# Nine stages in three blocks, a new opening of the selective scan, and no products whose results nobody reads

## The chip, the cores and the metric

The kernel runs on the 8 NeuronCores of one Trainium2 chip. Each core computes one batch element, with the same program and the same weights, and no core waits for another. The metric is the device time of the slowest core in microseconds (us). An engine is called by the profile's name: PE is TensorE (PEld its weight loads), DVE VectorE, ACT ScalarE, POOL GpSimd, SP the queue of SyncE, which issues the DMAs.

## The reference, cut to what matters

A tower over 8 sequences of 375 frames with 64 channels. Each of the nine stages reads the hidden state of 367 frames by 128 channels, most through a layernorm, and adds its result to it:

```
h = tokenize(x)                      # convolution of 9 taps, normed by window, tanh, relu
h = h + phazor_attention(ln(h))      # 8 heads, complex decaying states, a scan over time
h = h + expert_choice(ln(h))         # 16 experts, each takes its best frames
h = h + layernorm(selective_scan(ln(h)))
h = h + top_two(ln(h))               # 8 experts, with a layernorm of each expert's output
h = h + full_attention(ln(h))
h = h + wave_ffn(ln(h))              # 64 waves, sines and cosines by table index
h = h + window_attention(ln(h))
h = h + top_two(ln(h))               # 8 experts
```

The selective scan: `u, z = ln(h) @ W_in`; `u` passes a causal convolution of 4 taps in each of its 256 channels and a silu; from the result come a time step (`dt = softplus(...)`), rows B and C of 32 states, and the recurrence `s = exp(dt*A)*s + dt*u*B`, `y = sum(s*C)`, for every channel and state.

## The kernel before

The hidden state stays on chip as a tile of 128 channels by 367 frames (`hidden`). Each stage is a function that allocates its tiles and semaphores (`Stage`, L64), opens a block with a program for each engine (`ctx.enter_context(nc.Block())`), and closes it. At the end of a block all engines meet: each drains, counts up one semaphore, and goes on when POOL, which has counted them, releases it. Every stage's DVE program ends with a wait for its own last addition, so nothing passes the block's end before `hidden` is written. Behind the block `Stage.end` (L71 to L74) has POOL clear each of the stage's semaphores with an instruction of its own (L73), and POOL's work of the next stage comes behind these. The last stage, `store`, is a block with the output DMA alone.

In nearly all stages work begins with `LayerNorm` (L368): PE centres the tile (L383), ACT squares it (L405), PE takes the mean with products of one column (L388), ACT takes the root (L407), DVE inverts it (L417), PE spreads it over the partitions (L395), and DVE multiplies (L420, `normed`). ACT's program begins with a root of a constant (L403), so that the table of the root is loaded ahead.

`keep_clock` (L360 to L365) is a loop of products of the identity with `centre` into a spare bank; nobody reads it. It is called with 23 in `tokenize`, with 2 at three places of each layernorm (`IN_NORM`), with 4 at the end of six stages (`AT_END`), with 2 ahead of the layernorm behind the scan (`post`), and with 12 and 2 at the end of the first `top_two` (`IN_TAIL`): 117 products, which the profile shows as 234 matmuls, since a float32 product is two of them.

`tokenize` also has POOL build the first table of turning factors; the next stage's POOL program goes on with it (L165, then L112 and L113), makes a part of the second table, adds the odd columns and then starts its steps, of which there are 64 (`driven`, L775). ACT makes products for the same tables, and DVE makes eight tiles `u` from PE's values (L547, L892) before step 0.

In `selective_scan` (L1149) the opening is a chain across three engines. PE projects (L1190), ACT copies `u` (L1258), DVE convolves both halves with a first tap and three more (L1315, L1318), ACT takes the silu (L1262), PE makes the row of `dt` (L1195) and the rows of B and C (L1202). ACT takes the size, its exponential and a logarithm (L1267, L1271, L1273), DVE the linear part (L1329), then copies the rows of B and splits them in three bfloat16 parts (L1333, L985 to L993), and builds `dt` in eight operations (L1338 to L1351). POOL splits the rows of C. Then the loop over 32 states: POOL multiplies with B (`h`, L1299), ACT takes the decays (L1284, L1285), DVE scans (L1373) and multiplies with C (L1365), PE sums.

Loads of later stages are queued on SP inside earlier stages; those of the last `top_two` in `full_attention`, whose POOL program clears `wave_pick` (L1716).

Of the kernel before, what the change touches and what calls it, by code (L numbers as in the profile page):

```python
# [63 lines left out]
class Stage:  # L64


    def __init__(self, nc, ctx, name):
        self.nc, self.ctx, self.name, self.sems = nc, ctx, name, []
        ctx.callback(self.end)
# [9 lines left out]
    def sem(self, name):  # L79
        self.sems.append(self.nc.alloc_semaphore(f"{self.name}_{name}"))  # L80
        return self.sems[-1]

# [106 lines left out]
def tokenize(nc, g, early):  # L189
    lam = float(np.float32(1.0 / (1.0 + 1e-7)))  # L190
    eps = 1e-7
    with ExitStack() as ctx:
        s = Stage(nc, ctx, "tok")
# [15 lines left out]
        block = ctx.enter_context(nc.Block())  # L209
# [15 lines left out]
        def _(pool):  # L225
# [13 lines left out]
            for n in LEVELS:  # L239
                done(tables.level(n, done))  # L240
            tables.carries()
# [3 lines left out]
            first.odd_sums()  # L245

        @block.tensor
        def _(pe):
# [14 lines left out]
            keep_clock(nc, g, 23)  # L263
# [27 lines left out]
        def _(dve):  # L291
# [62 lines left out]
            dve.wait_ge(norm.ready, 1)  # L354


SPARE_BANK = 3
IN_NORM, AT_END, IN_TAIL = 2, 4, 12


def keep_clock(nc, g, products):


    for _ in range(products):
        nc.tensor.matmul(g.ps[:, SPARE_BANK, 0:DIM], g.ident[:, :], g.centre[:, :], start=True, stop=True)  # L365


class LayerNorm:  # L368
# [4 lines left out]
    def __init__(self, nc, g, s, src, dst, name="ln"):  # L373
        self.nc, self.g, self.src, self.dst = nc, g, src, dst
        self.squares, self.std = s.sb(name + "_squares", [DIM, PADDED]), s.sb(name + "_std", [DIM, CHUNKS])
        self.root_first = s.sb(name + "_root_first", [DIM, 1])
# [4 lines left out]
    def tensor(self, pe):  # L381
# [3 lines left out]
        keep_clock(nc, g, IN_NORM)  # L385
# [5 lines left out]
        keep_clock(nc, g, IN_NORM)  # L391
# [6 lines left out]
        keep_clock(nc, g, IN_NORM)  # L398

    def scalar(self, act):  # L400
        nc, g = self.nc, self.g

        nc.scalar.activation(self.root_first[:, :], g.eps5[:, :], ACT.Sqrt)  # L403
# [33 lines left out]
def phazor_attention(nc, g, later_loads):  # L437
# [37 lines left out]
    with ExitStack() as ctx:  # L475
        s = Stage(nc, ctx, "phz")
# [25 lines left out]
        block = ctx.enter_context(nc.Block())  # L502
# [19 lines left out]
        def _(pe):  # L522

# [151 lines left out]
            keep_clock(nc, g, AT_END)  # L675

        @block.scalar
        def _(act):
# [49 lines left out]
            read_k(0)  # L728
            act.wait_ge(pads_set, 1)
# [145 lines left out]
        def _(dve):  # L875
# [104 lines left out]
            dve.wait_ge(added, 1)  # L980
# [23 lines left out]
def expert_choice(nc, g, loads):  # L1004
# [7 lines left out]
    with ExitStack() as ctx:  # L1012
        s = Stage(nc, ctx, "moe0")
# [16 lines left out]
        block = ctx.enter_context(nc.Block())  # L1030

        @block.sync
        def _(sp):

            dma_loads(sp, g, loads)
# [3 lines left out]

# [4 lines left out]
        def _(pe):  # L1044
            norm.tensor(pe)
# [42 lines left out]
            keep_clock(nc, g, AT_END)  # L1088
# [14 lines left out]
        def _(dve):  # L1103
            done = Steps(dve, step)
# [42 lines left out]
            dve.wait_ge(added, 1)  # L1147


def selective_scan(nc, g):  # L1150

    parts, states, conv = 2, 32, 4
    DECAY_BANKS, Y_BANKS, B_BANK, C_BANK, DT_BANK, OUT_BANK = (0, 2), (4, 5), 6, 7, 6, 7
    RING = 3
    with ExitStack() as ctx:
        s = Stage(nc, ctx, "ssm")
# [7 lines left out]
        bc_mid = [s.sb(f"bc_mid{n}", [96, FRAMES], BF16) for n in range(2)]  # L1164
        bc_rest = [s.sb(f"bc_rest{n}", [96, FRAMES]) for n in range(2)]
        d_a = [g.ps[:, bank:bank + 2, :].rearrange("p b c -> p (b c)")[:, 0:parts * FRAMES] for bank in DECAY_BANKS]
# [7 lines left out]
        (proj_ready, proj_read, step, conv_done, silu_done, w_ready, x_ready, dt_row_read, dt_row_ready, astep,  # L1174
         sizes_ready, dt_ready, parts_ready, c_copied, c_step, c_left, c_parts_ready, lane_b, lane_c, b_copied,
         driven, decays_ready, starts_set, scanned, products_ready, summed, skipped, y_ready, out_ready, copied,
         shifted, added) = (s.sem(n) for n in (
             "proj_ready", "proj_read", "step", "conv_done", "silu_done", "w_ready", "x_ready", "dt_row_read",
             "dt_row_ready", "astep", "sizes_ready", "dt_ready", "parts_ready", "c_copied", "c_step", "c_left",
             "c_parts_ready", "lane_b", "lane_c", "b_copied", "driven", "decays_ready", "starts_set", "scanned",  # L1180
             "products_ready", "summed", "skipped", "y_ready", "out_ready", "copied", "shifted", "added"))
# [1188 lines left out]
```

## Time and profile before

| | us |
|---|---|
| median of 3 runs | 655.18 (653.75 to 677.88) |
| the profiled execution | 655.55 |
| its slowest core, core 1, first to last instruction | 653.8 |
| the other cores | 640.5 to 649.4 |

| stage (core 1) | from, to us | PE busy | DVE busy | granted clock |
|---|---|---|---|---|
| phazor attention | 26.3 to 247.3 | 190.25 | 195.56 | 0.98 |
| expert choice | 247.3 to 283 | 33.11 | 20.12 | 0.91 |
| opening of the scan | 283 to 314 | 16.73 | 20.69 | 0.65 |
| its loop | 314 to 397 | 68.16 | 79.39 | 0.78 |
| first top two | 405 to 463.2 | 56.45 | 39.98 | 0.94 |
| full attention | 463.2 to 509.3 | 42.05 | 17.66 | 0.81 |
| waves | 509.3 to 583.2 | 49.84 | 57.72 | 0.55 |
| window attention | 583.2 to 600.1 | 13.75 | 5.48 | 0.85 |
| last top two | 600.1 to 651 | 49.10 | 12.39 | 1.00 |

The granted clock is TensorE's, as a share of its full 2.4 GHz; 0.50 is 1.2 GHz. A stage ends with DVE's addition into `hidden`. The time that the profile gives lies 1.75 us above the slowest core's span.

### The profile page before, as it was taken

How to read it: one execution, taken by the hardware profiler on the slowest of the kernel's cores; microseconds unless marked ns; L12 is line 12 of the kernel's file. 1: busy time of each engine (PE TensorE's matmuls, PEld its weight loads, DVE VectorE, ACT ScalarE, POOL GpSimd, SP SyncE). 2: the span in 40 equal slices, each digit the busy share in tenths (PEclk: the TensorE clock that was granted, in tenths of full speed). 3: DMA queues.
4: the chain of work that ended last, by engine and by line, in shares of the span. 5: the costliest groups of instructions: out<-in, count | busy, mean ns of one | idle time of the engine just before them, and what ended most of it. 6: DMA issues, size and time to landing. Idle time of an engine off the chain costs nothing. (4 is left out here: it accounts for less than half of the span.)

```text
span 653.8 us, 11371 instructions; the slowest of 8 cores (640.5 to 653.8 us)
## 1 busy us (share of the span) xinstructions
PE 545.5 (83%) x4164; PEld 321.1 (49%) x4164; DVE 469.3 (72%) x896; ACT 310.6 (48%) x722; POOL 257.2 (39%) x288
## 2 busy tenths in 40 slices
PE   6868989899999778984588889999899377787997
PEld 4534445544554445551244437788644311146786
DVE  6548999999999975647999993578551799803312
ACT  4460874654740004234656651533214499954542
POOL 4697899988875612002666650111300000000000
PEclk9779999999999999885588888899968755568999
DMA  6002200010010005700000000000420000000000
GB/s 132 18 12 64 81 14 14 1 26 3 1 25 2 2 2 165 248 0 0 1 0 1 1 1 2 1 1 1 156 104 1 0 2 1 1 1 1 1 1 12
DMA packets 12968, 17.89 MB, mean 27 GB/s; under 512 B 6417, under 2 KB 11506, under 8 KB 12146
## 3 DMA queue, kind: packets, MB, share of 16 engines
q1 hardware_dynamic: 12914, 17.18, 9.0%
q8 instruction: 33, 0.54, 0.3%
q14 instruction: 21, 0.17, 0.1%
HBM read 15.48 MB, written 0.19 MB: 24 GB/s over the span
## 5 line engine op out<-in xcount | busy, mean ns | idle before, releaser
L775 POOL TENSOR_TENSOR phz_driven<-phz_u,phz_drive 128x736 f32<-128x736 f32 x64 | 103.4, 1618 | 22.6 <-PE ps L559 20.0
L575 PE MATMUL ps<-phz_back,ident 64*64 64x184 f32 x1024 | 54.8, 327 | 15.1 <-DVE phz_z L935 14.8
L559 PE MATMUL ps<-phz_driven,ident 64*64 64x184 f32 x1024 | 58.0, 340 | 10.6 <-POOL phz_driven L775 8.1
L896 DVE TENSOR_TENSOR_SCAN ps<-phz_decays,ps 128x400 f32<-128x400 f32 x64 | 63.7, 995 | 2.8 <-DVE ps L919 0.2
L1299 POOL TENSOR_TENSOR ssm_h<-ssm_u,ssm_b_lane 128x734 f32<-128x734 f32 x32 | 51.7, 1616 | 30.9 <-ACT ssm_b_lane L1279 25.6
L1954 PE MATMUL ps<-wave_wav,wave_pick 128*32 128x367 f32 x256 | 42.8, 819 | 22.5 <-ACT wave_wav L1977 22.5
L910 DVE TENSOR_TENSOR phz_back<-ps,phz_turn 128x736 f32<-128x736 f32 x64 | 59.2, 924 | 2.2
L547 PE MATMUL ps<-normed,phz_v_lanes 128*128 128x367 f32 x128 | 56.2, 526 | 3.5 <-DVE phz_u L892 3.4
L559 PEld LDWEIGHTS ps<-phz_driven,ident 64*64 64x64 f32 x1024 | 34.8, 134 | 46.0 <-POOL phz_driven L775 24.4
L176 ACT ACTIVATE phz_prod<-phz_turn,phz_starts 128x46 f32<-128x46 f32 x224 | 52.2, 331 | 6.1 <-POOL phz_turn L113 6.1
L1373 DVE TENSOR_TENSOR_SCAN ssm_h<-ps,ssm_h 128x734 f32<-128x734 f32 x32 | 53.7, 1679 | 1.6 <-POOL ssm_h L1299 1.1
L1232 PE MATMUL ps<-ssm_hc,ident 128*128 128x367 f32 x128 | 54.5, 559 | 0.0
L575 PEld LDWEIGHTS ps<-phz_back,ident 64*64 64x64 f32 x1024 | 36.0, 133 | 31.3 <-DVE phz_back L910 23.0
L1459 PEld LDWEIGHTS ps<-moe_w,moe_hid 128*128 128x128 f32 x384 | 45.8, 194 | 3.5 <-issue 0.6
L1459 PE MATMUL ps<-moe_w,moe_hid 128*128 128x128 f32 x384 | 45.8, 277 | 0.0
L2059 POOL MEMSET win_mask<- 128x256 f32 x1 | 0.3, 311 | 115.1 <-issue 115.1
L1449 PE MATMUL ps<-normed,moe_w 128*128 128x367 f32 x128 | 44.2, 490 | 0.5 <-DVE normed L420 0.5
L1504 ACT ACTIVATE moe_hid<-ps,moe_b 128x367 f32<-128x367 f32 x64 | 33.6, 564 | 19.9 <-PE ps L1449 19.1
L892 DVE SCALAR_TENSOR_TENSOR phz_u<-ps,phz_vb,phz_k_rep 128x367 f32<-128x367 f32 x64 | 37.8, 592 | 5.1 <-PE ps L547 4.8
L1954 PEld LDWEIGHTS ps<-wave_wav,wave_pick 128*32 128x32 f32 x256 | 9.6, 159 | 54.6 <-ACT wave_wav L1977 32.2
L365 PE MATMUL ps<-centre,ident 128*128 128x128 f32 x234 | 36.1, 297 | 0.0
L365 PEld LDWEIGHTS ps<-centre,ident 128*128 128x128 f32 x234 | 33.2, 209 | 5.1 <-issue 3.4
(442 smaller groups left out, 1012.8 us busy)
## 6 DMA issues: line engine op xcount, KB each, us to landing
moe_w<-in_moe_w SPq DMA_DIRECT2D x4, 2048.0 KB
moe_w<-in_moe_w SPq DMA_DIRECT2D x2, 1024.0 KB, 6.5
phz_drive<-phz_drive SPq DMA_DIRECT2D x16, 92.0 KB, 2.2
phz_wk<-in_wk_w SPq DMA_DIRECT2D x1, 512.0 KB
phz_wq<-in_wq_w SPq DMA_DIRECT2D x1, 512.0 KB
moe_gamma<-in_moe_gamma SPq DMA_DIRECT2D x1, 512.0 KB
moe_b<-in_moe_b SPq DMA_DIRECT2D x1, 512.0 KB
tok_w<-in_tok_kernel SPq DMA_DIRECT2D x1, 256.0 KB, 3.6
```

Source lines behind the costliest of these rows:

```text
L176: ins = self.nc.scalar.activation(self.in_block(self.prod[c], p)[:, :, tile, :], self.in_block(self.turn, p)[:, :, tile, :], ACT.Copy, sca ...
L365: nc.tensor.matmul(g.ps[:, SPARE_BANK, 0:DIM], g.ident[:, :], g.centre[:, :], start=True, stop=True)
L547: nc.tensor.matmul(g.ps[:, v_bank(n), 0:FRAMES], g.v_lanes[h % 2][:, t, :], g.normed[:, 0:FRAMES], start=True, stop=True).then_inc(v_fille ...
L559: ins = nc.tensor.matmul(rows_of_blocks()[to * HALF:(to + 1) * HALF, x, :, :, TERMS:].rearrange("p a k c -> p k a c"), g.ident[rows, rows] ...
L575: ins = nc.tensor.matmul(out[to * HALF:(to + 1) * HALF, :].rearrange("p (a c) -> p a c", c=SPAN), g.ident[rows, rows], back[n % 2][rows, x ...
L775: nc.gpsimd.tensor_tensor(driven[n % 2][:, :, :, :], u[h % 2][:, :, c * SPAN:(c + 1) * SPAN].unsqueeze(1).broadcast_to(shape), g.drive_tab ...
L896: nc.vector.tensor_tensor_scan(g.ps[:, STATE_BANK, 0:2 * SCANNED], decays[n // SPANS % 2][:, :, :, :].rearrange("p t k c -> p (t k c)"), b ...
L910: tt(back[n % 2][:, :, :, :, :].rearrange("p x a k (m q) -> p (x a) k m q", q=STRIDE), blocks, turns, ALU.mult).then_inc(turned, 1)
L1232: ins = nc.tensor.matmul(g.ps[:, Y_BANKS[k], 0:FRAMES], g.ident[:, :], hc[st % RING][:, k, :], start=(st == 0), stop=(st == states - 1))
L1373: nc.vector.tensor_tensor_scan(flat, d_a[st % sides], flat, 0.0, ALU.mult, ALU.add).then_inc(scanned, 1)
L1459: ins = nc.tensor.matmul(out, hid[e % 2][:, k, c * DIM:(c + 1) * DIM], w.w2[:, e, k, :], start=(k == 0), stop=(k == inner - 1))
L1954: ins = nc.tensor.matmul(g.ps[group * rows:(group + 1) * rows, SUM_BANK, 0:FRAMES], g.wave_pick[:, part, n * rows:(n + 1) * rows], wav[b % ...
```

## The change

Three edits are made together.

First, the nine stages and the store open only three blocks (`Chapter`): tokenize, phazor attention and expert choice; the scan and the first `top_two`; the rest and the store. Inside a chapter an engine waits, at the start of a stage, for one semaphore of the stage before (`last_added`; for the second stage that is tokenize's `normed`) where it touches what that stage used; ACT doesn't wait, nor POOL in phazor attention. A chapter's end clears the semaphores of all its stages. The tile of the early root is shared. The loads of the last `top_two` now wait until POOL has cleared `wave_pick`.

Second, `keep_clock` and all its calls are gone.

Third, the opening of the scan: PE does the convolution of the second half, as four products with diagonal matrices (`taps`, made by DVE from the identity); ACT copies the rows of B, POOL splits them and those of C in place with four operations each; the early exponential takes one column; the exponential and sign of A move behind the logarithm; the first product with B is DVE's.

```diff
+class Chapter:
+    def __init__(self, nc, ctx):
+        self.stages, self.last_added = [], None
+        ctx.callback(self.end)
+        self.block = ctx.enter_context(nc.Block())
+    def end(self):
+        for stage in self.stages:
+            stage.end()
+    def wait_for_stage_before(self, eng):
+        if self.last_added is not None:
+            eng.wait_ge(self.last_added, 1)
...
-            keep_clock(nc, g, 23)
...
-        keep_clock(nc, g, IN_NORM)
             pe.wait_ge(self.squared, 2)
...
+def parts_in_place(eng, done, parts, rows, rest):
+    done(eng.tensor_copy(parts[:, :], rows[:, :]))
+    done(eng.tensor_tensor(rest[:, :], rows[:, :], parts[:, :], ALU.subtract))
+    done(eng.tensor_copy(parts[0:64, :], rest[0:64, :]))
+    return eng.tensor_tensor(parts[0:32, :], rest[0:32, :], parts[0:32, :], ALU.subtract)
...
+            pe.wait_ge(taps_ready, 1)
+            pe.wait_ge(proj_read, 2)
+            for lag in range(conv):
+                ins = nc.tensor.matmul(g.ps[:, CONV_BANK, lag:FRAMES], taps[:, lag, :], u[:, 1, 0:FRAMES - lag],
+                                       start=(lag == 0), stop=(lag == conv - 1))
+            ins.then_inc(conv_summed, 1)
...
-            for k in range(parts):
-                act.wait_ge(conv_done, k + 1)
-                nc.scalar.activation(uc[:, k, :], uc[:, k, :], ACT.Silu).then_inc(silu_done, 1)
-            done(nc.scalar.activation(a_neg[:, :, :], g.ssm_a_log[:, :, :], ACT.Exp))
+            act.wait_ge(conv_done, 1)
+            nc.scalar.activation(uc[:, 0, :], uc[:, 0, :], ACT.Silu).then_inc(silu_done, 1)
+            act.wait_ge(conv_summed, 1)
+            nc.scalar.activation(uc[:, 1, :], g.ps[:, CONV_BANK, 0:FRAMES], ACT.Silu, bias=conv_b[:, 1:2]
+                                 ).then_inc(silu_done, 1)
+            nc.scalar.activation(exp_first[:, :], g.ones[:, 0:1], ACT.Exp)
...
+            act.wait_ge(x_ready, 1)
+            nc.scalar.copy(bc_rows[0][:, :], g.ps[0:96, 0, 0:FRAMES]).then_inc(b_rows_copied, 1)
             nc.scalar.activation(lnw[:, :, :], small[:, :, :], ACT.Ln, bias=g.ones[:, 0:1]).then_inc(sizes_ready, 1)
             act.wait_ge(x_ready, 2)
             nc.scalar.copy(bc_rows[1][:, :], g.ps[0:96, 1, 0:FRAMES]).then_inc(c_copied, 1)
+            done(nc.scalar.activation(a_neg[:, :, :], g.ssm_a_log[:, :, :], ACT.Exp))
+            done(nc.scalar.mul(a_neg[:, :, :], a_neg[:, :, :], -1.0))
...
-            for st in range(states):
+            for st in range(1, states):
                 pool.wait_ge(b_copied, st + 1)
...
+            dve.wait_ge(dt_ready, 2)
+            dve.wait_ge(b_copied, 1)
+            nc.vector.tensor_tensor(h[0][:, :, :], u[:, :, :],
+                                    b_lane[0][:, :].unsqueeze(1).broadcast_to([DIM, parts, FRAMES]), ALU.mult
+                                    ).then_inc(first_driven, 1)
...
+            sp.wait_ge(g.pick_cleared, 1)
             dma_loads(sp, g, g.moe3_loads)
...
+        with ExitStack() as rest:
+            g.chapter = Chapter(nc, rest)
+            full_attention(nc, g)
+            wave_ffn(nc, g)
+            window_attention(nc, g)
+            top_two(nc, g, "moe3", False)
+            store(nc, g)
```

## Rows read from the trace of the kernel before

**Rows 1.** Spans of the cores and their mean granted clock.
```profile
core 1: 653.8 us, clock 0.864
core 2: 643.1 us, clock 0.910
```
**Rows 2.** Products that nobody reads, all of them: durations ns, first and last start.
```profile
L365 PE MATMUL ps<-centre,ident x234: 270/275/561, 12.6 to 605.1; 128*128 128x128 f32 x117
```
**Rows 3.** Semaphore clears behind the last top two (651 to 654 us) and behind tokenize.
```profile
L73 POOLq EVENT_SEMAPHORE_RANGE_CLEAR  x30: 44/44/44, 651.4 to 653.4; - x30
...
L73 POOLq EVENT_SEMAPHORE_RANGE_CLEAR  x29: 44/44/48, 26.8 to 29.1; - x29
```
**Rows 4.** Timeline from window attention into the last top two: start, duration, idle before.
```profile
599.55 0.54 DVE L2134 TENSOR_TENSOR hidden<-hidden,ps 128x367 f32<-128x367 f32 x1 [3.80 <-PE ps L2096]
600.67 1.28 ACT L403 ACT_TABLE_LOAD   x1 [2.38 <-PEq L2042]
600.71 0.85 PE L383 MATMUL ps<-hidden,centre 128*128 128x367 f32 x2 [0.30 <-PEq L2042]
602.08 0.46 ACT L405 ACTIVATE moe_ln_squares<-ps 128x367 f32<-128x367 f32 x1
602.59 0.83 PE L388 MATMUL ps<-mean_mat,moe_ln_squares 128*128 128x1 f32 x6 [0.58 <-ACT moe_ln_squares L405]
603.98 0.93 PE L395 MATMUL ps<-ident,moe_ln_std 128*128 128x128 f32 x6
605.63 2.71 PE L1449 MATMUL ps<-normed,moe_w 128*128 128x367 f32 x8 [0.27 <-DVE normed L420]
```
**Rows 5.** Timeline of the end of tokenize and the start of phazor attention.
```profile
21.91 1.44 PE L388 MATMUL ps<-mean_mat,tok_ln_squares 128*128 128x1 f32 x6 [0.55 <-ACT tok_ln_squares L405]
24.20 1.49 PE L395 MATMUL ps<-ident,tok_ln_std 128*128 128x128 f32 x6
25.73 0.54 DVE L420 TENSOR_TENSOR normed<-normed,ps 128x367 f32<-128x367 f32 x1 [1.87 <-PE ps L395]
26.84 1.56 PE L531 MATMUL ps<-normed,phz_wk 128*128 128x367 f32 x2 [0.30 <-PEq L192]
29.24 3.12 POOL L165 TENSOR_TENSOR phz_prod<-phz_turn,phz_starts 128x368 f32<-128x368 f32 x4 [5.48 <-issue]
33.94 1.22 DVE L892 SCALAR_TENSOR_TENSOR phz_u<-ps,phz_vb,phz_k_rep 128x367 f32<-128x367 f32 x2 [0.36 <-PE ps L547]
38.19 1.61 POOL L775 TENSOR_TENSOR phz_driven<-phz_u,phz_drive 128x736 f32<-128x736 f32 x1
```
**Rows 6.** Timeline of the opening of the scan.
```profile
290.71 0.48 ACT L1258 ACTIVATE ssm_u<-ps 128x367 f32<-128x367 f32 x1 [0.21 <-PE ps L1190]
295.23 0.51 ACT L1262 ACTIVATE ssm_uc<-ssm_uc 128x367 f32<-128x367 f32 x1 [1.48 <-DVE ssm_uc L1318]
297.18 4.82 PE L1202 MATMUL ps<-ssm_uc,ssm_w_bc 128*96 128x367 f32 x8
299.94 0.52 DVE L1333 COPY ssm_bc_rows<-ps 96x367 f32<-96x367 f32 x1
303.28 1.12 DVE L1338 TENSOR_SCALAR ssm_diff<-ssm_small 128x734 f32<-128x734 f32 x1
311.52 1.60 POOL L1299 TENSOR_TENSOR ssm_h<-ssm_u,ssm_b_lane 128x734 f32<-128x734 f32 x1 [5.27 <-DVE ssm_u L1351]
314.05 1.69 DVE L1373 TENSOR_TENSOR_SCAN ssm_h<-ps,ssm_h 128x734 f32<-128x734 f32 x1 [0.43 <-ACT ps L1285]
```
**Rows 7.** Stretches with the busy time of each engine and PE's granted clock.
```profile
292.00:294.50 2.50, 0.89 (x3) 0.34 (x2) 2.40 (x5) 1.73 (x4) 0.00 (x0) 0.81 0.00 0
294.50:298.00 3.50, 2.62 (x5) 1.28 (x5) 0.85 (x3) 2.56 (x4) 0.00 (x0) 0.51 0.00 0
592.50:595.00 2.50, 0.20 (x2) 0.05 (x1) 2.36 (x9) 2.31 (x7) 0.00 (x0) 0.99 0.00 0
595.00:598.40 3.40, 3.40 (x16) 3.40 (x17) 0.72 (x3) 1.13 (x4) 0.00 (x0) 0.50 0.00 0
```

More of the change, by code:

```diff
@@ L64, with __init__ @@
 class Stage:
-    def __init__(self, nc, ctx, name):
+    def __init__(self, nc, ctx, name, chapter=None):
         self.nc, self.ctx, self.name, self.sems = nc, ctx, name, []
-        ctx.callback(self.end)
+        if chapter is None:
+            ctx.callback(self.end)
+        else:
+            chapter.stages.append(self)
     def end(self):
@@ L244, in _ @@
             done(first.odd_products())
-            first.odd_sums()
+            done(first.odd_sums())
         @block.tensor
@@ L353, in _ @@
             norm.vector(dve)
-            dve.wait_ge(norm.ready, 1)
+        g.chapter.last_added = norm.ready
 SPARE_BANK = 3
[L358 to L365, printed above, removed]
 class LayerNorm:
@@ L501, in phazor_attention @@
         crossed = (crossed_even, crossed_odd)
-        block = ctx.enter_context(nc.Block())
+        block = g.chapter.block
         @block.sync
@@ L522, in _ @@
         def _(pe):
+            g.chapter.wait_for_stage_before(pe)
             def fill_k(h):
@@ L1307, in _ @@
             nc.vector.tensor_copy(pick[:, :], g.ssm_pick[:, :])
+            for lag in range(conv):
+                ins = nc.vector.tensor_scalar(taps[:, lag, :], g.ident[:, :], g.ssm_conv_w[:, 1, conv - 1 - lag:conv - lag], None,
+                                              ALU.mult)
+            ins.then_inc(taps_ready, 1)
             norm.vector(dve)
@@ L1929, in wave_ffn @@
              "step", "copied", "projected", "silu", "added"))
-        block = ctx.enter_context(nc.Block())
+        block = g.chapter.block
         def wave_of(m, b):
@@ L2053, in window_attention @@
              "normal", "turned", "turn_copied", "out_ready", "added"))
-        block = ctx.enter_context(nc.Block())
+        block = g.chapter.block
         w = g.win_w
@@ L2168, in audio_tower @@
             (g.pick_rows[:, :], "pick_rows"), (g.moe0_b2[:, :], "moe0_b2"), (g.moe0_w2[:, :, :], "moe0_w2"))]
+        opening = ExitStack()
+        g.chapter = Chapter(nc, opening)
         with ExitStack() as first:
@@ L2269, in audio_tower @@
         loads.append((g.win_w[:, :, :], g.d["win_w"], g.win_loaded))
-        expert_choice(nc, g, loads)
-        selective_scan(nc, g)
-        top_two(nc, g, "moe1", True)
-        full_attention(nc, g)
-        wave_ffn(nc, g)
-        window_attention(nc, g)
-        top_two(nc, g, "moe3", False)
-        store(nc, g)
+        with opening:
+            expert_choice(nc, g, loads)
+        with ExitStack() as middle:
+            g.chapter = Chapter(nc, middle)
+            selective_scan(nc, g)
+            top_two(nc, g, "moe1", True)
+        with ExitStack() as rest:
[5 more added lines that the diff above has]
+            store(nc, g)
 def kernel(**inputs):
```

177 lines of the change are left out of this document (96 added, 81 removed).

## The prediction

> **What bounds the kernel now.** I read the cores first [rows 1]. Core 1 is the slowest; its mean granted clock is 0.864 where core 2 has 0.910, and it ends 10.7 us later. The sum is made on core 1, against the profiled execution's 655.55 us (span 653.8 and 1.75 around it), which stands 0.4 us over the median of 655.18.
>
> Then the stages, as the table of time and profile has them. No engine bounds the kernel as a whole. Phazor attention is DVE's (195.56 busy of 221 us), so is the scan's loop (79.39 of 83); the last top two is PE's (49.10 of 50.9), the waves ACT's and DVE's. Between them lie chains in which three engines wait for each other: nine layernorms, the opening of the scan, the ends of the stages. All three edits fall on these chains, so nearly everything they take away or add counts in full.
>
> Third, the timeline at a stage's end [rows 4]. `hidden` is written at 600.09. The next stage's first PE product starts at 600.71 and ACT's table load at 600.67; the squares wait for that load, until 602.08. From there to the next stage's first product (605.63) all is a chain through PE, ACT and DVE.
>
> Fourth, the products that nobody reads: 234 of 270 to 561 ns [rows 2]. They lie in PE's waiting time, so their own time costs next to nothing, and taking them out gives next to nothing. What they may hold up is the clock.
>
> **The ends of the blocks.** Seven of nine joints lose their meeting of all engines. A wait for one semaphore costs 0.1 us or less, as between the squares' end at 602.54 and L388 at 602.59 [rows 4]. At the joint to the last top two the first product then starts at about 600.2, and with the root's table already loaded (ACT has been idle for 2.38 us [rows 4]) the squares at 601.05 and not 602.08: 1.0 us. The joint from the waves to window attention has the same load, 1.0; at the one from full attention to the waves DVE's preparations come before the norm and leave 0.6. Those into expert choice and the first top two have no load on them: 0.5 each. The store starts 0.4 earlier. Where blocks stay apart (into the scan, into full attention) I take 0.2 together. Sum: 4.2 us.
>
> **Phazor's opening.** POOL ends its tokenize work at about 23.8 and starts again at 29.24, after 5.48 us [rows 5]: it waits for the meeting, then clears 29 semaphores, 26.8 to 29.1 [rows 3]. It then works without a gap into step 0, at 38.19. With no meeting this run of work begins 5.4 us earlier. What is late next: the eighth tile `u`, done at 35.16 [rows 5], which would come at 34.7 with PE 0.45 us earlier, and ACT's odd columns, about as late. So step 0 starts at about 34.8 and the gain is 3.4 us. Bounds: 1 us, if ACT's products for later tables hold POOL again, and 5.
>
> **The scan's opening.** Before, the second silu starts at 295.23 and the first scan at 314.05 [rows 6]. PE's convolution starts when the projection is done, at about 292, and its four products (eight matmuls) take as long as the projection's eight, some 3 us: the silu stays where it is. The early exponential costs what that of A did. Then DVE no longer copies and splits the rows of B, which is 299.94 to 303.28 [rows 6], 3.3 us; ACT's copy of these rows stands ahead of the logarithm, which DVE has not reached by then. POOL's splits run beside DVE and may slow it a little. Behind `dt` the old order paid POOL's product (1.60) and a table load beside it before the scan, 311.52 to 314.05 [rows 6], 2.5 us; the new one pays 0.95 for DVE's product, the table being loaded ahead. The exponential of A and its sign lie beside DVE's chain, the four `taps` beside the norm's wait for the squares. DVE takes linear part and difference back to back, which saves some 0.4. In all 5.3 us. If the clock is at half in this opening, projection and convolution take 0.60 us a matmul, as L1202 does [rows 6], in place of the 0.34 of L1449 [rows 4], and the gain falls to about 2.
>
> **The clears.** This is what the change adds without saying so. A chapter clears the semaphores of all its stages at its end. Behind the last block stand those of full attention (28), waves (21), window (21) and top two (30), 100 clears. The 30 of today run from 651.4 to 653.4 beside the output DMA, 0.071 us each [rows 3]; the store then was a block of its own behind them. Now it is in the chapter, and the clears come after it, with nothing beside them: 7.1 us, if the time counts them, as the span does, which goes to the last instruction of any kind. By the 29 clears of tokenize, 0.082 each, it would be 8.2; the lower bound is 0, if they are outside the time. The two other chapter ends clear 90 and 82, 6.4 and 5.9 us, while POOL is not yet needed: the scan asks it for the rows of B 16 us later; full attention needs its cleared tiles some 8 us after its start, and gets them at about 7.6. The loads of the last top two start 11 us later than now, and still have over 100.
>
> **The clock.** The trace has no layernorm without the idle products, so this is bounded by its nearest rows. Where PE did 0.20 us of work in 2.5, the clock was at half in the following stretch, 595 to 598.4; where it did 0.89 in 2.5, again, 294.5 to 298 [rows 7]. A layernorm without idle products has about 2.6 us of PE work in the 5.5 from `hidden` to the next stage [rows 4], and 0.83 of it is products of one column. That is between these and the dense stages, nearer to the quiet side. A norm at half clock is priced by tokenize's: L388 takes 1.44 and not 0.83, L395 1.49 and not 0.93 [rows 4, 5]; with 0.3 for L383 that is 1.5 us a norm. A stage start at half clock is priced by L1202 against L1449, 0.60 and 0.34 a matmul: of 3.4 us, as long as the stretch from 595 lasted, 1.5 are lost where PE leads. Bounds: 0; and all of eight norms (12) with seven starts (10.5), or starts twice as long, over 30. I take half of the eight norms, 6.0, and six in ten of the seven starts (phazor, expert choice, scan, both top twos, full and window attention), 6.3: 12.3 us, nearer to the middle than to an end since the dense work on either side will cover part of the norms.
>
> **Sum:** 655.55 - 4.2 - 3.4 - 5.3 + 7.1 + 12.3 = 662.1. I predict 662 us, 1% slower, with 656 to 668 for this case.
>
> **The rivals.** (a) The clock holds through most norms. Then 655.55 - 12.9 + 7.1 = 649.8, or 653 with a few stretches at half. For it: 2.6 us of work in 5.5 is far more than the 0.20 in 2.5. Against: it was 0.89 in 2.5 once, and the clock fell. The Trainium skill, "TensorE: Matmul & The Clock Gate", Part 1, says that the ramp penalty is under 1% of a typical kernel's span; by that the clock would add at most 6.5 us and the sum be 656 or less. The trace speaks against it: on core 1 the waves and half of full attention run at half clock.
> (b) The clock falls in every norm, and the stages behind start at half for two such stretches where their own work is too thin to bring it back (window attention, full attention, the scan's opening). Norms 12, starts 13: 655.55 - 12.9 + 7.1 + 25 = 675; this case spans 668 to 678, and is slower than before by over 2%. It decides where the clock costs more than 18.5 us. For it: in the norm, PE waits for ACT and DVE at each step, and goes on waiting when all get faster.
> (c) The clears behind the store are not in the time, or run beside something: 662 - 7 = 655.
> (d) Core 1's extra loss goes away: it ran at 0.81 of the clock in parts of expert choice, scan and top two, where core 2 did not, and trails it by 10.7 us [rows 1]. With less PE work that may not come: 662 - 9 = 653. Against: the dense stages in which it began are unchanged.
> (e) The shorter ends bring nothing because PE's warm start, not the meeting, set them; that is within the 4.2.
>
> **How the numbers follow.** Chances: forecast 0.47, (a) 0.18, (b) 0.17, (c) 0.10, (d) 0.08. A change of 2% (642 to 668) is about what a measurement of this kernel tells from none. Faster by more needs (a) with (c) or (d): 0.04. Slower by more is (b) and the forecast's upper edge: 0.19. Within: 0.77. The range, 649 to 671, takes in (c), (d) and most of (a), and leaves out the far part of (b) and the near end of (a), about 0.2.
>
> **What would show it.** The clears: 100 of them after the output DMA's landing, with the span ending 7 us behind it. The clock: 0.50 in stretches at norms, L388 at 1.4 and L395 at 1.5 us; if they stay at 0.83 and 0.93 it is (a). Phazor: L165 right behind L113 at about 24, step 0 near 35. The scan: from the second copy of `u` to the first scan in 18.0 us where it was 23.3 [rows 6]; if over 20.5, the cold convolution ate it. Joints: 0.1 us from `hidden` to L383, and no table load between. Wrong would be a kernel whose stage lengths from `hidden` to `hidden` don't change by these terms, or whose last instruction follows the DMA at once.

## The result: 2.9% slower, and the profile after

The changed kernel takes 671.9 us (median of four runs, 670.7 to 673.2) where the kernel before takes 653.8 and 655.2 beside it: a ratio of 1.029, 95% interval 1.023 to 1.035. Some executions of these kernels come out slower because the cores of one die show a lower granted clock; they count in the medians of times, not in the ratios. The prediction said 662 us and a range of 649 to 671. Repeated on another chip, where no core of the profiled run was at 0.81, the ratio was 1.025 (1.015 to 1.035). So the changed kernel is slower; the first comparison puts it over 2%, the repeat leaves that open. The time lies outside the range, by a little.

The cores come first again, as in [rows 1]. The profiled run has 671.26 us.

```profile
core 2: 662.3 us, clock 0.854
core 3: 658.7 us, clock 0.861
...
core 5: 666.7 us, clock 0.823
core 6: 669.4 us, clock 0.827
```

Six cores (0, 1 and 4 to 7) showed 0.81 of the clock for 122 to 125 us between 262 and 425, as cores 0 and 1 did before, for 137 and 138 us; core 1 ends 4.7 us behind core 3, the other five 8 to 11. The stages below are therefore read on core 3, which had none of it, and the table has medians over the 8 cores. In the column of the changed kernel it has the repeat, in which no core was at 0.81. A stage goes from the end of DVE's addition into `hidden` to the end of the next. The other columns are the experiments below, each a kernel of its own: the kernel before without idle products; the changed kernel with range clears; the same with all idle products, with those of the norms alone, and with those of the stages' ends alone (all in us):

| stretch | before | changed, repeat | before, no idle products | range clears | and all idle products | and the norms' only | and the ends' only |
|---|---|---|---|---|---|---|---|
| start to phazor's end | 246.5 | 244.9 | 248.8 | 245.4 | 242.9 | 243.8 | 245.2 |
| expert choice | 32.7 | 34.3 | 34.7 | 34.3 | 32.3 | 32.3 | 33.0 |
| scan, to its first scan | 30.6 | 29.7 | 31.8 | 29.7 | 27.4 | 27.1 | 30.1 |
| scan, the rest | 89.6 | 89.2 | 90.0 | 88.9 | 88.9 | 88.9 | 88.9 |
| first top two | 55.1 | 59.1 | 59.5 | 59.1 | 54.6 | 55.2 | 57.7 |
| full attention | 43.4 | 49.4 | 49.3 | 49.3 | 44.4 | 46.6 | 45.1 |
| waves | 74.6 | 73.3 | 75.2 | 73.3 | 73.3 | 73.3 | 73.5 |
| window attention | 15.3 | 17.4 | 19.1 | 17.4 | 16.5 | 17.8 | 17.0 |
| last top two | 50.8 | 52.5 | 52.8 | 52.6 | 49.9 | 49.9 | 51.3 |
| from there to the start of the last instruction | 2.8 | 9.9 | 3.3 | 3.2 | 3.3 | 3.4 | 3.2 |
| whole, to the start of the last instruction | 642.9 | 659.3 | 664.0 | 652.9 | 633.8 | 639.0 | 645.3 |

Each line is a median of its own, so a column does not add up exactly. At phazor's end the 8 cores of the kernel before lie 5 us apart (244.3 to 249.4), so a difference of a microsecond in the first line says little.

**The joint** to the last top two answers [rows 4] (timeline, core 3: start, duration, idle before):

```profile
595.61 0.54 DVE L2181 TENSOR_TENSOR hidden<-hidden,ps 128x367 f32<-128x367 f32 x1 [2.18 <-PE ps L2143]
...
596.20 0.89 PE L394 MATMUL ps<-hidden,centre 128*128 128x367 f32 x2 [0.63 <-DVE hidden L2181]
...
597.12 0.48 ACT L413 ACTIVATE moe_ln_squares<-ps 128x367 f32<-128x367 f32 x1 [0.97 <-PE ps L394]
...
597.65 0.83 PE L398 MATMUL ps<-mean_mat,moe_ln_squares 128*128 128x1 f32 x6 [0.56 <-ACT moe_ln_squares L413]
...
599.04 1.65 PE L404 MATMUL ps<-ident,moe_ln_std 128*128 128x128 f32 x6 [0.56 <-DVE moe_ln_std L425]
600.72 0.54 DVE L428 TENSOR_TENSOR normed<-normed,ps 128x367 f32<-128x367 f32 x1 [1.74 <-PE ps L404]
...
601.41 4.69 PE L1491 MATMUL ps<-normed,moe_w 128*128 128x367 f32 x8 [0.72 <-DVE normed L428]
```

The joint does what was forecast: the product follows `hidden` after 0.05 us and the squares start 0.97 behind it, where they started 1.99 behind. Then it is given back: L404 takes 1.65 us for the 0.93 of L395, and the first eight products 4.69 for 2.71. They do the same work at half clock. That this is for want of the idle products within the norm is shown below, by the kernel with those alone.

**Full attention** lost most. Its start on core 3 (first products, then the windows of this stretch in the changed kernel and in the kernel with all idle products; columns: length, then PE, PE's weight loads, DVE, ACT and POOL busy, granted clock, DMA):

```profile
456.61 1.56 PE L394 MATMUL ps<-hidden,centre 128*128 128x367 f32 x2 [1.19 <-PEq L2324]
...
458.74 1.44 PE L398 MATMUL ps<-mean_mat,att_ln_squares 128*128 128x1 f32 x6 [0.57 <-ACT att_ln_squares L413]
...
460.74 1.65 PE L404 MATMUL ps<-ident,att_ln_std 128*128 128x128 f32 x6 [0.56 <-DVE att_ln_std L425]
462.38 0.74 POOL L1753 MEMSET att_va<- 128x768 f32 x1 [17.53 <-issue]
...
463.11 1.62 PE L1830 MATMUL ps<-normed,att_wq 128*128 128x384 f32 x2 [0.72 <-DVE normed L428]
```
```profile
456.00:468.60 12.60, 10.14 (x24) 5.84 (x24) 2.06 (x6) 2.78 (x6) 4.98 (x4) 0.50 0.01 1
```
```profile
445.40:453.00 7.60, 6.87 (x36) 4.79 (x36) 2.06 (x6) 2.11 (x6) 4.97 (x4) 1.00 0.13 24
```

From `hidden` to the end of the projections it is 12.6 us at 0.50, and 7.6 at 1.00 in the other kernel. The row of POOL stands behind the 82 clears (456.5 to 462.3), which hold it until 462.38. Nothing waits for it there. Either kernel also runs a later part of this stage at half clock (core 3: 475.7 to 489.4 in the changed kernel; with all idle products the half clock only begins at 456.2, and lasts to 473.2). What the start lost is not won back later.

**The end** answers [rows 3] (all clears behind the output, core 6):

```profile
L76 POOLq EVENT_SEMAPHORE_RANGE_CLEAR  x100: 44/44/44, 662.0 to 669.4; - x100
```

**The scan's opening** answers [rows 6] (timeline, core 3):

```profile
284.42 4.46 PE L1211 MATMUL ps<-normed,ssm_w_in 128*128 128x367 f32 x8 [0.72 <-DVE normed L428]
...
291.39 0.57 ACT L1288 ACTIVATE ssm_uc<-ps,ssm_cols 128x367 f32<-128x367 f32 x1 [1.12 <-PE ps L1217]
...
299.70 1.48 DVE L1386 SCALAR_TENSOR_TENSOR ssm_lnw<-ssm_diff,ssm_lnw 128x734 f32<-128x734 f32 x1
...
301.21 1.09 DVE L1387 TENSOR_TENSOR ssm_lnw<-ssm_lnw,ssm_h 128x734 f32<-128x734 f32 x1
...
304.98 3.05 DVE L1395 TENSOR_TENSOR ssm_h<-ssm_u,ssm_b_lane 128x734 f32<-128x734 f32 x1
...
305.64 3.84 POOL L1336 TENSOR_TENSOR ssm_h<-ssm_u,ssm_b_lane 128x734 f32<-128x734 f32 x2
...
308.06 1.69 DVE L1414 TENSOR_TENSOR_SCAN ssm_h<-ps,ssm_h 128x734 f32<-128x734 f32 x1
```

Two things eat the gain. The projection is at half clock (4.46 us, where core 3 took 2.71 before); the convolution behind it is not. And DVE's instructions stretch beside POOL's splits, 1.09 to 1.48 us, above all the first product with B, 3.05 us where the forecast had 0.95. It ends 0.8 us behind the end of POOL's first product (305.64 and 1.60). From the second copy of `u` to the first scan it is 20.8 us on core 3, where the forecast had 18.0 (23.6 on this core before). With the clock up (products back, below) it is still 20.4, so this part of the miss is not the clock's.

**Phazor's opening** answers [rows 5] (core 3):

```profile
22.71 3.12 POOL L185 TENSOR_TENSOR phz_prod<-phz_turn,phz_starts 128x368 f32<-128x368 f32 x4 [0.26 <-POOL phz_turn L133]
...
22.95 1.65 PE L404 MATMUL ps<-ident,tok_ln_std 128*128 128x128 f32 x6 [0.56 <-DVE tok_ln_std L425]
...
33.75 0.60 DVE L901 SCALAR_TENSOR_TENSOR phz_u<-ps,phz_vb,phz_k_rep 128x367 f32<-128x367 f32 x1 [0.23 <-PE ps L556]
34.43 1.60 POOL L784 TENSOR_TENSOR phz_driven<-phz_u,phz_drive 128x736 f32<-128x736 f32 x1 [1.56 <-DVE phz_u L901]
```

POOL goes on without the pause of 5.48 us, and step 0 then waits 1.56 us for the eighth `u`: the tiles are paced by PE at half clock. How much depends on the clock in tokenize's norm. In the kernel before, L395 took 0.93 or 0.94 us there on cores 0, 3 and 4, whose step 0 starts at 35.3 to 35.4, and 1.49 on the other five, where it starts at 36.5 to 38.8. The prediction worked from core 1, one of the five. In the changed kernel L404 takes 1.65 on all eight.

### The profile page after: what moved, and what is told of

Same layout as the page of the kernel before. It is cut to its first block and busy times, and to the rows that moved or that the text cites. A ratio compares the mean times of both kernels' runs of the same rounds, so it can differ in the third digit from the quotient of the medians.

```text
span 669.4 us, 10841 instructions; the slowest of 8 cores (658.7 to 669.4 us)
## 1 busy us (share of the span) xinstructions
PE 535.4 (80%) x3938; PEld 302.5 (45%) x3938; DVE 466.3 (70%) x887; ACT 311.5 (47%) x725; POOL 262.0 (39%) x291
## 5 line engine op out<-in xcount | busy, mean ns | idle before, releaser
L784 POOL TENSOR_TENSOR phz_driven<-phz_u,phz_drive 128x736 f32<-128x736 f32 x64 | 103.4, 1618 | 25.5 <-PE ps L568 20.4
L919 DVE TENSOR_TENSOR phz_back<-ps,phz_turn 128x736 f32<-128x736 f32 x64 | 59.1, 924 | 2.2
L556 PE MATMUL ps<-normed,phz_v_lanes 128*128 128x367 f32 x128 | 57.9, 543 | 3.2 <-DVE phz_u L901 3.0
L1491 PE MATMUL ps<-normed,moe_w 128*128 128x367 f32 x128 | 47.2, 517 | 1.4 <-DVE normed L428 1.4
L1998 PEld LDWEIGHTS ps<-wave_wav,wave_pick 128*32 128x32 f32 x256 | 9.6, 158 | 55.2 <-ACT wave_wav L2020 32.3
L944 DVE TENSOR_TENSOR phz_z<-ps,phz_q_rep 128x368 f32<-128x368 f32 x64 | 33.9, 530 | 0.0
L1259 PEld LDWEIGHTS ps<-ssm_hc,ident 128*128 128x128 f32 x128 | 27.9, 226 | 10.9 <-issue 10.5
```

The lines of the kernel that those rows point to most:

```text
L556: nc.tensor.matmul(g.ps[:, v_bank(n), 0:FRAMES], g.v_lanes[h % 2][:, t, :], g.normed[:, 0:FRAMES], start=True, stop=True).then_inc(v_fille ...
L784: nc.gpsimd.tensor_tensor(driven[n % 2][:, :, :, :], u[h % 2][:, :, c * SPAN:(c + 1) * SPAN].unsqueeze(1).broadcast_to(shape), g.drive_tab ...
L919: tt(back[n % 2][:, :, :, :, :].rearrange("p x a k (m q) -> p (x a) k m q", q=STRIDE), blocks, turns, ALU.mult).then_inc(turned, 1)
L1259: ins = nc.tensor.matmul(g.ps[:, Y_BANKS[k], 0:FRAMES], g.ident[:, :], hc[st % RING][:, k, :], start=(st == 0), stop=(st == states - 1))
L1491: nc.tensor.matmul(g.ps[:, k, 0:FRAMES], w.w1[:, e, k * DIM:(k + 1) * DIM], x[:, 0:FRAMES], start=True, stop=True).then_inc(up_ready, 1)
L1998: ins = nc.tensor.matmul(g.ps[group * rows:(group + 1) * rows, SUM_BANK, 0:FRAMES], g.wave_pick[:, part, n * rows:(n + 1) * rows], wav[b % ...
```

## The experiments

All ratios are to the kernel before on the same chip. The theory now: the idle products held the clock, and the other edits give what was forecast, less a contention of DVE and POOL in the scan's opening. The rivals: POOL comes too late, or the forecast's own split is right. "The cores' median" is that of the last line of the table, from one execution; the same median in other executions of a kernel lies up to 3 us off, in most within 1.5. Cuts in the code are marked with three dots, and where an edit stands at several places one of them is shown.

### All idle products back

```diff
+            keep_clock(nc, g, 23)
...
+        keep_clock(nc, g, IN_NORM)
...
+            keep_clock(nc, g, AT_END)
```

> The changed kernel with all of the idle products back in their old places, so that only three blocks and the new opening of the scan are left of the change. Theory C (the clock): comparing a core of each kernel that runs without the 0.81 limit, the changed kernel loses 4.0 us in the first top two, 5.8 in full attention, some 2 in window attention and 1.7 in the last top two, all of it in norms and first products at 0.50 of the clock. With the products back those stages return to their old lengths or below them by the joint's 0.5 to 1, and the end keeps its 7 us of clears: 17 to 22 us faster than the changed kernel, about 4 us faster than before the change. Rival P (POOL late): the 90 and 82 clears between the blocks hold POOL, and with it the tiles that the scan and full attention wait for; then full attention keeps at least 4 of its 5.8 us here. Rival F (the forecast's own figure): 12 us faster than the changed kernel and some 5 slower than before.

Measured: 644.9 us, ratio 0.990 (0.987 to 0.993). The median of the cores is 639.8 where the changed kernel has 659.3: 19.5 us come back, not 12. (Over all executions that go into the ratios, the cores' median differs by 19.4 here, by 21.0 in the next experiment and by 19.1 between the two kernels with range clears.) Full attention returns to 44.3, with the 82 clears still ahead of POOL's work, so rival P is out. This is the cleanest answer to the prediction: the other two edits together made the kernel faster, clears included, and taking out the idle products cost more than they gave.

### The idle products taken out, alone

```diff
-        keep_clock(nc, g, IN_NORM)
...
-            keep_clock(nc, g, AT_END)
```

> The kernel before without its idle products, nothing else changed. Theory C: the same stretches at half clock as in the changed kernel, 16 to 24 us slower than before, with L388 and L395 at 1.4 and 1.5 us in nearly every norm and full attention longer by 5 to 6 us. Forecast's figure: 12.3 us slower. Rival S (shorter chains): the clock falls in the changed kernel because its joints and the scan's opening are denser in waiting; the old kernel with its longer pauses at the joints then loses at least as much, 24 us or more. If it loses under 8, the idle products were not what the changed kernel lacks.

Measured: 667.2 us, ratio 1.025 (1.023 to 1.027), 15.5 us slower; by the cores' median 21.1 (642.9 to 664.0). The two differ because with the idle products the cores end less alike: before, they end between 639 and 650 us in the runs without 0.81, here between 662.7 and 665.3. The loss lies in the same stages as in the changed kernel, and in the waves and the rest of the scan a little, so it doesn't need shorter joints. It is 1.6 us more than the 19.5, and not the 24 or more of rival S, which is out.

### One clear for a range of semaphores

```diff
-        for sem in self.sems:
-            self.nc.gpsimd.sem_clear(sem)
+        numbers = sorted(sem.num for sem in self.sems)
+        while numbers:
+            first = last = numbers.pop(0)
+            while numbers and numbers[0] == last + 1:
+                last = numbers.pop(0)
+            self.nc.gpsimd.sem_clear(range(first, last + 1))
```

> The changed kernel with each stage's semaphores cleared by one instruction for each run of neighbouring numbers in place of one for each semaphore, so the end has a handful of clears where it has 100. Theory: the clears stand behind the output's landing with nothing beside them, 0.071 us each, and the time counts them: 6.5 to 7 us faster than the changed kernel, all of it after the output DMA; full attention and the scan keep their lengths, since nothing waits for POOL there. Rival P: another 1 us or more comes off the starts of the scan and of full attention. Rival N: the time does not count them, and it stays within 1 us.

Measured: 657.9 us, ratio 1.010 (1.007 to 1.013); by the cores' median 6.4 us faster than the changed kernel. The stretch behind the last `hidden` falls from 9.9 to 3.2 us; the 100 clears are five (core 5):

```profile
L80 POOLq EVENT_SEMAPHORE_RANGE_CLEAR  x5: 88/151/197, 656.0 to 656.6; - x5
```

Full attention stays at 49.3 and the scan's opening at 29.7: at the other block ends the clears cost nothing, as forecast.

### The new opening alone

```diff
+def own(stage, nc, g, *more):
+    with ExitStack() as alone:
+        g.chapter = Chapter(nc, alone)
+        stage(nc, g, *more)
```

> The kernel before with the new opening of the scan alone: every stage has a block of its own and the idle products stand. Forecast: 5.3 us less from the stage's start to the first scan. Theory B (both engines on one memory side): in the changed kernel the difference of 1.05 to 1.48 for each of DVE's instructions beside POOL's splits of C, where they took 0.92, and 3.05 in place of 0.95 for the first product with B, took 3.6 us of those 5.3; with the clock up it gives 1.5 to 3 us here. Theory C alone (it was only the cold projection and convolution) gives 4.5 to 5.3. The time of the kernel falls by as much, 0.2 to 0.8%.

The edit is against the changed kernel, here with all idle products and every stage in a block of its own; the shared tile of the early root and the later loads of the last `top_two` also stay.

Measured: 645.0 us, ratio 0.991 (0.989 to 0.993). The opening takes 27.4 us on all eight cores instead of 30.6, and the loop 74.6 instead of 75.1, 3.7 together. The opening's 3.2 is just above theory B's 1.5 to 3, and short of the 4.5 to 5.3 of the clock alone. DVE's first product with B takes 3.05 us here too, with the clock up, so its length is no matter of the clock; the next kernels test it directly.

### Products back and range clears together

```diff
+            keep_clock(nc, g, AT_END)
...
+            self.nc.gpsimd.sem_clear(range(first, last + 1))
```

> The changed kernel with all idle products back and with the semaphores cleared by the range. If the two losses are independent, their sizes add: 644.9 us of the kernel with the products back, less the 6.8 us by which its end (9.99 us from the last hidden to the last instruction) is longer than the 3.16 of the kernel with range clears: 638 us, a ratio of 0.979 to before. If the clears hid something else (the store's landing, a queue), the gain is under 5 us.

Measured: 638.3 us, ratio 0.984 (0.981 to 0.987), where 638 and 0.979 were expected. The two losses add: the cores' median of 633.8 is 6.0 us below that of the kernel with products back.

### POOL held for DVE's first product

```diff
-            pool.wait_ge(dt_ready, 2)
+            pool.wait_ge(first_driven, 1)
             for st in range(1, states):
```

> As the kernel with products back and range clears, but POOL waits for DVE's first product with B before it starts the second (it waited for the scan's input alone). Theory B (two engines on one memory side): DVE's first product took 3.05 us because POOL's product, 1.60 us, began 0.67 us behind it; with POOL held it takes 1.0 to 1.6 us, the first scan starts at 25.8 to 26.0 us from the stage's start where it started at 27.41, and the loop keeps its 74.6, since the second product is then ready at 27.4 to 27.7, when the first scan ends: 1.0 to 1.6 us faster than the kernel beside it. Rival D: DVE's product is slow by itself (a broadcast operand, two outputs of 768 columns): it stays at 3 us, and the wait only puts the second product off: 0 to 1.5 us slower.

Measured: the opening takes 25.85 us on every core (27.41 before the edit) and the loop 74.75. Of the whole, 638.8 us (0.979 to 0.988) cannot be told from the kernel beside it; the cores' median is 631.1 against 633.8. Timelines of core 0, first the kernel without the wait, then with it:

```profile
297.40 3.05 DVE L1416 TENSOR_TENSOR ssm_h<-ssm_u,ssm_b_lane 128x734 f32<-128x734 f32 x1
...
298.07 3.85 POOL L1357 TENSOR_TENSOR ssm_h<-ssm_u,ssm_b_lane 128x734 f32<-128x734 f32 x2
```
```profile
301.77 1.43 POOL L1015 TENSOR_TENSOR ssm_bc_parts<-ssm_bc_rest,ssm_bc_parts 32x367 bf16<-32x367 f32 x1
...
302.50 1.48 DVE L1416 TENSOR_TENSOR ssm_h<-ssm_u,ssm_b_lane 128x734 f32<-128x734 f32 x1
...
304.07 3.17 POOL L1357 TENSOR_TENSOR ssm_h<-ssm_u,ssm_b_lane 128x734 f32<-128x734 f32 x2 [0.86 <-DVE ssm_h L1416]
```

3.05 becomes 1.48, still beside the last step of POOL's split, which ends at 303.20. Either way DVE's product ends 0.8 us behind an instruction of POOL: behind this step here, behind POOL's first product (298.07 and 1.60) without the wait. Rival D is out.

### DVE's first product reads B from PSUM

```diff
+            nc.tensor.matmul(g.ps[:, CONV_BANK, 0:FRAMES], pick[:, 0:1].broadcast_to([96, DIM]), bc_parts[0][:, :],
+                             start=True, stop=True).then_inc(first_lane, 1)
             lanes_b(0)
...
-            dve.wait_ge(b_copied, 1)
+            dve.wait_ge(first_lane, 1)
             nc.vector.tensor_tensor(h[0][:, :, :], u[:, :, :],
-                                    b_lane[0][:, :].unsqueeze(1)
+                                    g.ps[:, CONV_BANK, 0:FRAMES].unsqueeze(1)
```

> As the kernel with products back and range clears, but DVE's first product reads the row of B where TensorE left it, in PSUM (TensorE writes it once more, to a bank of its own), and not the copy in SBUF; POOL is not held. Theory B: only an instruction of DVE that reads both operands from SBUF is kept waiting by POOL's product; then this one takes 0.9 to 1.1 us while POOL's runs beside it, the first scan starts at 25.3 to 25.6 us where it was 27.41 (25.85 with POOL held), and the loop stays at 74.6 or less. Rival: any work of POOL on SBUF slows it; it takes 1.5 us or more and the first scan starts at 26 or later.

Measured (core 0):

```profile
297.50 1.43 POOL L1015 TENSOR_TENSOR ssm_bc_parts<-ssm_bc_rest,ssm_bc_parts 32x367 bf16<-32x367 f32 x1
...
298.23 0.92 DVE L1419 TENSOR_TENSOR ssm_h<-ssm_u,ps 128x734 f32<-128x734 f32 x1
...
298.90 3.16 POOL L1360 TENSOR_TENSOR ssm_h<-ssm_u,ssm_b_lane 128x734 f32<-128x734 f32 x2
...
299.19 3.26 DVE L1438 TENSOR_TENSOR_SCAN ssm_h<-ps,ssm_h 128x734 f32<-128x734 f32 x2
```

The same product takes 0.92 us with POOL's split beside it for 0.70 us and POOL's product for the last 0.25, and the first scan starts at 25.29 us from the stage's start (median). So what slowed it was the second operand in SBUF while POOL read SBUF. The Trainium skill, "SBUF — State Buffer", section "SBUF: two separate sides", says that VectorE and GpSimd share a pair of ports, taken for a whole instruction, and that an instruction of VectorE with two inputs in SBUF takes part in this only against one of GpSimd that reads SBUF; these three rows, 3.05, 1.48 and 0.92 us, agree. The ratio is 0.977 (0.970 to 0.985), from runs of 633.4, 634.5 and 641.5 us. By the cores' median it is the fastest kernel of the study, 628.4 us; by the ratio it cannot be told from the two kernels above. The intervals of all three lie below 1, but that they are 2% faster than the kernel before is not shown.

### Which idle products matter

The changed kernel with range clears, first with the products of the norms alone, then with those of the ends alone.

```diff
+        keep_clock(nc, g, IN_NORM)
```

> The changed kernel with range clears and the 54 idle products inside the layernorms, without those of tokenize (23) and of the stages' ends (40). Without any the 8 cores' median is 652.9, with all it should be 633. Theory N (the clock falls within a norm and the stage behind it pays): the norms' products alone bring back most of it, 13 us or more, so 640 or less; what stays lost is full attention's start, where the end of the first top two is quiet, up to 5 us. Rival E (the quiet ends set the clock): 6 us or less come back here, and more in the kernel with the ends' products alone. Forecast's split, norms 6.0 and starts 6.3 of 12.3: half comes back.

Measured: 644.1 and 642.7 us; the cores' median is 639.0. So 13.9 of the 19.1 us between 652.9 and 633.8 come back with 54 of the 117 products. Expert choice, the scan's opening and the last top two have their full speed; full attention stays 2.2 longer, window attention 1.3.

```diff
+            keep_clock(nc, g, AT_END)
...
+                keep_clock(nc, g, IN_TAIL)
```

> The changed kernel with range clears and the idle products at the ends of the stages and in the tail of the first top two alone (40), none in the norms and none in tokenize. Theory N: norms and first products stay at half clock, L388 near 1.4 and L395 near 1.5 us; 3 to 7 us come back, nearly all in full attention, 49.3 down to 44 or 45 us. Rival E: 10 us or more come back.

Measured: 653.6 us, ratio 1.007 (1.004 to 1.009); the cores' median is 645.3, so 7.6 us come back, a little more than expected: 4.2 in full attention, 1.4 in the first top two, 1.3 each in expert choice and the last top two. The parts sum to 21.5 and not 19.1, though tokenize's 23 products are in neither: where both would hold the clock, one is enough.

### The changed kernel again

No edit.

> The changed kernel itself, beside the kernel before, on a chip that need not limit its cores to 0.81 of the clock. The first comparison gave a ratio of 1.029, with five cores at 0.81 for some 140 us in the profiled run of the changed kernel. Sum of the experiments: the kernel with range clears (median of its cores 652.9, ratio 1.010) and 6.7 us of clears: median of the cores 659.6, ratio 1.020. If it comes at 1.027 or more without any core at 0.81, the sum lacks a term; if some cores show 0.81, the slowest of them trails the others by about 10 us.

Measured: 668.0 us, ratio 1.025 (1.015 to 1.035), where 1.020 was expected. The profiled run (664.1 us) has no core at 0.81, and the cores' median is 659.3, as summed. In another run, 671.9 us, two cores end at 669 and 670 and the rest between 658 and 662: the 0.81 can cost the slowest core 8 to 10 us in either kernel.

### Three blocks alone

```diff
-        block = ctx.enter_context(nc.Block())
+        block = g.chapter.block
...
-            dve.wait_ge(added, 1)
+        g.chapter.last_added = added
```

The edit is against the kernel before; the opening of the scan stays as it was there.

> Three blocks alone: the old opening of the scan and all idle products. From the other kernels: the kernel with products back, whose cores had a median of 639.8, and the 3.2 us of the scan's opening and 0.45 of its loop: 643.5, against 642.9 before; the joints and phazor's opening give 5 to 6 us, the clears take 7.1. If parts and sum agree within 1 us, the edits are independent with the clock up. Forecast's own terms: joints -4.2, phazor -3.4, clears +7.1, so -0.5.

Measured: 652.1 us, ratio 0.998 (0.994 to 1.002); the cores' median is 643.2, 0.3 above before. So the three blocks alone, with single clears, change nothing that can be measured. By stage, 3.9 us come off before phazor's end, 0.5 each off expert choice and the first top two, 1.3 off the waves, 1.0 off the last top two, and 6.9 are added at the end. Window attention is 1.2 longer, with its clock at half more often.

### Range clears in the kernel before

```diff
+            self.nc.gpsimd.sem_clear(range(first, last + 1))
...
-            self.nc.gpsimd.sem_clear(sem)
```

> The kernel before with range clears and nothing else: how much of phazor's opening was the 29 clears that held POOL from 26.8 to 29.1 us, and how much the meeting of the engines. Theory: POOL's run of work into step 0 begins 2.1 us earlier and step 0 with it (38.2 to 36.1 us; the median of the cores, 40.2, by as much), everything else keeps its length, the end loses 0.3 us at most since its clears lie beside the output DMA: 2 us faster. Rival: POOL then waits for something else (ACT's products, the DMA of the tables), and it gains under 0.5 us.

Measured: 650.4 us, ratio 0.998 (0.994 to 1.001), so no gain is shown where 2 us were expected. Step 0's product starts at 33.7 us where it was 36.7 (medians), and POOL's pause is 2.55 us (core 0) instead of 5.48 (core 1). But 1.8 of this is left at phazor's end and 0.4 at the end of the kernel. From the start of step 0's product to the end of the 64th it is 196.6 us here and 195.1 before (medians), and 195.2 to 196.0 in the kernels with idle products and the early start. Why the steps take longer was not settled.

## Why the prediction was wrong

**The clock** is the step that failed, by its size. The mechanism was as told: norms and starts at half clock. The term was 12.3 us and measured 19.5 (659.3 less 639.8), and 19.1 with range clears. Its two halves missed differently. "I take half of the eight norms, 6.0": from `hidden` to `normed`, the changed kernel's repeat against the kernel with products back (medians), the first top two and full attention pay 2.0 us each, window attention 1.0, tokenize 0.8, the last top two 0.7, expert choice 0.5, the scan 0.4 and the waves nothing, 7.4 in all. A norm wholly at half clock costs 2.0 there, not the 1.5 that the forecast took from tokenize's rows. Behind them stood "six in ten of the seven starts", 6.3 us, and here lies most of the miss: 12 us are left. Each start was priced as one stretch of 3.4 us, 1.5 lost. Behind their norms full attention pays 3.0, the first top two 2.5, the last 2.0, the scan's opening 1.9, expert choice 1.5, and the others 1.3 together. Full attention ran its first 12.6 us at half. Rival (b) had this, "the stages behind start at half for two such stretches", and gave 668 to 678 with 0.17. It deserved more: its argument, that PE goes on waiting when all get faster, fits the last top two. The reading against rival (a), that half of full attention runs at half clock before, is off too: on core 1 it is 17.1 of 46.1 us.

**The Trainium skill's rule**, "TensorE: Matmul & The Clock Gate", Part 1, a ramp penalty under 1% of a typical kernel's span, was set against the trace and given to rival (a). Here the stretches at half clock cost 19.5 us in 640, 3.0%. The measurement decides.

**The scan's opening**: forecast 5.3 us, or about 2 with the clock at half. With the clock up it gave 3.2 and the loop 0.5; with it down, 0.9 in the repeat. The step that failed is "POOL's splits run beside DVE and may slow it a little" together with "the new one pays 0.95 for DVE's product": it pays 3.05. Reading B from PSUM gives 5.3 from the opening (30.6 to 25.3), the forecast's number, though by other terms: DVE's chain is still slowed.

**The clears**: 7.1 forecast, 6.7 to 7.0 measured at the kernel's end, and nothing at the other two block ends. This step held, and rival (c) is out.

**The joints**: 4.2 forecast; 3.3 measured in four of them (0.5, 0.5, 1.3, 1.0, three blocks alone), while window attention became 1.2 longer. There, with range clears and all idle products, four of these are still running at half clock when `hidden` is ready; the first product starts 0.41 us behind it, where the changed kernel has 0.05 (medians), and takes 1.43 us on core 3 where it took 0.85 before. What nobody reads was free as long as it fell into a pause.

**Phazor's opening**: 3.4 forecast; step 0 starts 3.5 earlier with the clock up (36.7 to 33.2, medians; on the cores whose tokenize norm has the full clock, from 35.3 to between 31.6 and 32.0). In the changed kernel it starts 1.9 and 1.4 earlier in its two profiled runs, since the tiles `u` come at half clock.

**Rival (d)** failed: 0.81 came on six cores of the first profiled run, with less PE work than before, and on none of the repeat's. What brings it stays open.

The sum with measured terms, on the cores' median: 642.9 - 4.4 (opening alone) + 0.3 (blocks alone, clears in it) = 638.8, where 639.8 was measured, 1.0 more. The 19.5 of the clock lie between that and 659.3.

## What to carry to other kernels

Price a removed filler by the stretch that it protects, not by its own time: ask of each chain of short steps what PE does besides, and price the dense work behind the chain as well as the chain. Here 12 of the 19.5 us lay behind the norms. When a stage boundary is taken out, count what the end of a block did for all its stages, and where it now stands; five range clears did the work of 100. When work moves between DVE and POOL, look at where both operands lie: from PSUM, DVE's product was three times as fast beside POOL.

## What the runs showed of the hardware

- Idle products of 0.27 us each, 117 of them (234 matmuls), are worth 19 to 21 us in a kernel of 640, by the clock that TensorE is granted; the 54 within norms are worth 14.
- DVE's product of 128x734 took 3.05 us beside POOL's product with both operands in SBUF, 1.48 beside the last step of a split alone, and 0.92 with one operand in PSUM, beside that step and the start of POOL's product.
- A granted clock of 0.81 came to two cores of a die while the other two stayed at 1.00: in the kernel with three blocks alone cores 2 and 3 had it between 261 and 420 us and ended at 647.7 and 650.8, where core 0 ended at 639.8.
- Five clears of ranges, 88 to 197 ns each, did the work of 100; thirty single ones took 2.0 us [rows 3].
